# Small-head attention: heads paired on the 64-row halves of TensorE, separate score and trial banks, operands loaded in two parts

## What was changed

Only layers 2 and 3's attention and their operand layout change. A score pair is now two heads, one in rows 0 to 48, one in rows 64 to 112 of TensorE, into a two-bank PSUM tile, and one ScalarE instruction takes both. The diagonal mask of a score is split into two 64-row products for each head. Trials are one matmul of 48 rows each, without a mask matmul; VectorE adds the mask and reduces in one custom instruction (after a small memset). Trials, turned outputs and "late" outputs share three banks; there is one output bank. q and k are loaded in two parts, the first as soon as the last score that reads it is done. The first turn of a unit comes a few trials after its last trial; unit 0 starts its scores once the trials of half 0 are done, and takes the others in between, up to five a slot. A step of the values is weighed as a whole. The null value comes from an SBUF copy rather than by DMA.

```diff
-        ps = [s.ps(f"{tag}_ps{i}", [P, GRP]) for i in range(RING)]
-        pm = [s.ps(f"{tag}_pm{i}", [P, GRP]) for i in range(RING)]
-        po = [s.ps(f"{tag}_po{i}", [P, GRP]) for i in range(2)]
+        pairs = [s.ps(f"{tag}_pair{i}", [P, 2, GRP]) for i in range(2)]
+        banks = [s.ps(f"{tag}_bank{i}", [P, GRP]) for i in range(BANKS)]
+        po = s.ps(f"{tag}_po", [P, GRP])
...
 # trial, TensorE
-                    ins = nc.tensor.matmul(bank[:, 0:hi - lo], lhs, k[b][0:lead, 0, g, lo:hi], start=True, stop=not diag)
-                    if diag:
-                        ins = nc.tensor.matmul(bank[:, t * P - lo:hi - lo], ident_b[:, :], above_b[:, :], start=False, stop=True)
+                    ins = nc.tensor.matmul(bank[:, 0:hi - lo], q[b][rows, j, t // HT, t % HT * P:(t % HT + 1) * P],
+                                           k[b][rows, j, KEYS + lo:KEYS + hi], start=True, stop=True)
...
 # score, TensorE
-                        ins = nc.tensor.matmul(bank[:, lo - first:], k[b][0:terms[m], m, g, t * P:(t + 1) * P],
-                                               q[b][0:terms[m], m, half, g, lo - first:], start=m == 0, stop=m == NT - 1 and not diag)
-                    if diag:
-                        ins = nc.tensor.matmul(bank[:, lo - first:lo - first + P], ident_b[:, :], below_b[:, :], start=False, stop=True)
+                    for x in range(2):
+                        rows = head_rows(x, ROWS)
+                        ins = nc.tensor.matmul(pair[:, x, lo:], k[b][rows, j, KEYS + t * P:KEYS + (t + 1) * P], q[b][rows, j, half, lo:],
+                                               start=True, stop=not diag)
+                    for half_of in range(2) if diag else ():
+                        for x in range(2):
+                            rows = head_rows(x, 64)
+                            ins = nc.tensor.matmul(pair[:, x, lo:lo + P], halves_b[rows, 0, half_of, :], halves_b[rows, 1, half_of, :],
+                                                   start=False, stop=half_of == 1)
...
 # ScalarE
-                    nc.scalar.activation(e[st % E_RING][:, g, lo:], ps[n % RING][:, lo:], ACT.Exp, scale=scale).then_inc(exp_done, 1)
+                        nc.scalar.activation(e[e_at[st]][:, 2 * j:2 * j + 2, lo:], got[:, :, lo:], ACT.Exp, scale=scale).then_inc(exp_done, 1)
...
 # VectorE
-                    nc.vector.tensor_reduce(out=dst, in_=bank[:, 0:hi], op=ALU.max, axis=AX.X, negate=True).then_inc(trial_read, 1)
+                if kind == "max" and on_diagonal(m):
+                    j, t, part = what
+                    lo, hi = trial_keys(m)
+                    nc.vector.memset(mark[:, 16 + 2 * m + x:17 + 2 * m + x], 0.0)
+                    ins = nc.vector.tensor_tensor_reduce(
+                        out=dump[:, 0:hi - lo], in0=bank[:, 0:hi - lo], in1=above[:, GRP - (hi - lo):], scale=-1.0,
+                        scalar=neg_max_left[:, x, j, t % HT:t % HT + 1] if part else -MASKED, op0=ALU.add, op1=ALU.min,
+                        accum_out=neg_max[t // HT][:, x, j, t % HT:t % HT + 1])
+                elif kind == "max":
+                    j, t, part = what
+                    ins = nc.vector.tensor_reduce(out=neg_max_left[:, x, j, t % HT:t % HT + 1], in_=bank[:, :], op=ALU.max, axis=AX.X, negate=True)
...
 # order of TensorE's program
+                for n in range(NSLOT):
+                    score(i, b, n)
+                    for one in body_at[n] if before else first_at[n]:
+                        ...
+                            try_max(i, b, place[is_last][one], one, is_last)
+                    st = slots[n][0]
+                    of = (st - LAG) % NS
+                    ...
+                    if n in closes or not whole:
+                        if st >= LAG:
+                            weigh(i, b, of, parts)
```

More of the change, by code:

```diff
@@ L1003 @@
 class Heads:
+    G, J, OUT_ROWS = 4, 2, 32
+    MAX_ROW = 48
     def __init__(self, nc, tag, width, null):
         self.tag, self.width, self.null = tag, width, null
[L1008 to L1014, removed]
@@ L1022, in hold @@
-    def hold(self, s):
[L1025 to L1033, removed]
+        self.keys = SEQ + 2 * null
@@ L1548, in _, with stage_attend @@
                 take_out(last, 1, p)
[L1554 to L1572, removed]
+def stage_attend(c, h, scale):
+    nc, tag, G, J, W = c.nc, h.tag, h.G, h.J, h.width
+    KT, HT = SEQ // P, GRP // P
+    LOOPS = HEADS // G
+    KEYS = h.first_key
+    NULL, MAX_ROW, ROWS = KT, h.MAX_ROW, h.MAX_ROW + 1
+    LAG, E_RING, BANKS, DELAY = 2, 4, 3, 2
     steps = []
@@ L1576, in stage_attend @@
     NS = len(steps)
-    H0 = sum(1 for half, _ in steps if half == 0)
-    slots = [(st, g) for st, (_, t) in enumerate(steps) for g in range(1 if t == NULL else G)]
+    H0 = NS - sum(half for half, _ in steps)
+    slots = [(st, j) for st, (_, t) in enumerate(steps) for j in range(1 if t == NULL else J)]
     NSLOT = len(slots)
-    slot_end = [max(n for n, (s_, _) in enumerate(slots) if s_ == st) + 1 for st in range(NS)]
-    trials = [] if h.small else [("project", x, part) for part in range(2) for x in "qk"]
@@ L1584, in stage_attend @@
[L1584 removed]
+    first_slot = [slots.index((st, 0)) for st in range(NS)]
+    closes = {max(n for n, (at, _) in enumerate(slots) if at == st): st for st in range(NS)}
+    trials = []
     for half in range(2):
[L1586 to L1588 removed]
+        trials += [("max", j, t, part) for t in range(half * HT, (half + 1) * HT) for part in range(half + 1) for j in range(J)]
+        trials += [("null", half)] * h.null
+        trials += [("turn", half)]
@@ L1589, in stage_attend @@
     turn_at = [trials.index(("turn", half)) for half in range(2)]
[L1590 to L1598, removed]
+    NT = len(trials)
+    asked = [m for m in range(NT) if m not in turn_at]
+    assert len(asked) == NSLOT
+    own_at = {n: [m] for n, m in enumerate(asked[NSLOT - DELAY:])}
+    own_at[DELAY + 1] = [turn_at[1]]
@@ new lines, in stage_attend @@
+    body = [one for n in range(NSLOT) for one in body_at[n]]
+    last_body = [one for one in body if one[0] != "next"] + [("late", 1, 0)]
+    B = len(body)
+    HALF_1 = next(m for m in range(NT) if trials[m][0] == "max" and trials[m][2] >= HT)
+    LAST_A = max(n for n, (st, _) in enumerate(slots) if steps[st] == (1, HT - 1))
+    P0 = next(at for at, one in enumerate(body) if one[0] == "next")
+    M0 = B - P0
+    place = {is_last: {one: at for at, one in reversed(list(enumerate(of)))} for is_last, of in ((False, body), (True, last_body))}
@@ new lines, in stage_attend, with done_at @@
+    FIRST = 1 + next(at for at, one in enumerate(body) if one[0] == "next" and one[1] == turn_at[0])
+    waiting = [("early", at) for at in range(FIRST, B)] + body
+    normal = {one: n for n in range(NSLOT) for one in body_at[n]}
+    first_at = {}
+    for n in range(NSLOT):
+        first_at[n] = []
+        while waiting and len(first_at[n]) < 5 and normal.get(waiting[0], 0) <= n:
+            first_at[n].append(waiting.pop(0))
+    assert not waiting
+    def done_at(of, half, is_last):
+        return max((place[is_last and kind == "own"][kind, m, 1] - (B if kind == "next" else 0))
+                   for kind, items in (("own", own_at), ("next", next_at)) for ms in items.values() for m in ms if m in asked
+                   and (trials[m][1] if trials[m][0] == "null" else trials[m][2] // HT) == half)
@@ new lines, in stage_attend, with first_query @@
+    tiled = [st for st in range(NS) if steps[st][1] != NULL]
+    e_at = {st: n % E_RING for n, st in enumerate(tiled)}
+    e_at.update({st: E_RING + half for st, (half, t) in enumerate(steps) if t == NULL})
+    step_before = [next(m - NS if m >= st else m for m in (*range(st - 1, -1, -1), *range(NS - 1, st - 1, -1)) if e_at[m] == e_at[st])
+                   for st in range(NS)]
+    def first_query(st):
+        half, t = steps[st]
+        return 0 if t == NULL else max(0, t * P - half * GRP)
@@ new lines, in stage_attend @@
+        neg_max = [s.sb(f"{tag}_neg_max{half}", [P, 2, J, HT]) for half in range(2)]
+        neg_max_left = s.sb(f"{tag}_neg_max_left", [P, 2, J, HT])
+        max_rows = [s.sb(f"{tag}_max_rows{half}", [G * HT, P], BF16) for half in range(2)]
+        out_sb = s.sb(f"{tag}_out", [P, 2, GRP])
+        inverse = s.sb(f"{tag}_inverse", [P, 2, HT, G])
+        above = s.sb(f"{tag}_above", [P, GRP])
+        unused = s.sb(f"{tag}_unused", [P, BANKS, GRP])
+        halves = s.sb(f"{tag}_halves", [P, 2, 2, P])
@@ L1676, in trials_by @@
-        def trials_by(n):
-            start, end = (0.22, 1.18) if h.small else (0.04, 0.9)
-            passed = n // NSLOT + sum(slot_columns(m) + OVERHEAD for m in range(n % NSLOT + 1)) / sum(slot_columns(m) + OVERHEAD for m in range(NSLOT))
-            work = [trial_columns(m) + OVERHEAD for m in range(NT_ALL)]
-            due = (passed - start) / (end - start) * sum(work)
```

(123 more changed lines are left out.)

540 lines of the change are left out of this document (196 added, 344 removed).

## The computation

```python
# layer 2 (layer 3 is the same without rope and without the null key)
qs, ks = heads(x @ wq_sem, 4), heads(x @ wk_sem, 4)
qg, kg = rope(heads(x @ wq_geo, 4)), rope(heads(x @ wk_geo, 4))
v = heads(x @ wv, 8)
ks_full, kg_full, v_full = null key and null value put in front
scores = (qs @ ks_full.T + qg @ kg_full.T) * scale
scores = where(causal mask, scores, -1e9)
out = softmax(scores) @ v_full @ wo
```

## The kernel as it stood

| what | value |
|---|---|
| median of 3 runs | 2299.47 us |
| profiled execution: its own time, its span | 2304.71 us, 2303.1 us |
| exponentials of layer 2 (50 a unit) in 1500 to 1600 us | 137, so a unit in 36.5 us |
| exponentials of layer 3 (48 a unit) in 1900 to 2000 us | 144, so a unit in 33.3 us |
| score matmuls run (both layers) | about 1400 to 1700 and 1840 to 2130 us |
| PE, DVE, ACT busy over the whole span | 85%, 69%, 50% |
| TensorE clock granted in both stages once under way | 1.00 (its first 40 us in layer 2: 0.50 to 0.86) |
| layer 1's attention: start of one pair of 64-row matmuls of 256 columns (L1349) to the next pair (L1351) | 806.45 to 806.57 us |
| layer 1's attention: DVE custom reduce with mask, start to start, 128, 256, 384, 512 columns, no left part | 0.21, 0.35, 0.48, 0.61 us |

### Its profile

The page is one execution under the profiler, slowest core; times in us unless marked ns, Lnnn a source line. Parts: engine busy times, 40 slices in busy tenths (PEclk is TensorE's granted clock), DMA queues, the critical chain, the costliest instruction groups (busy, mean ns, idle before and its releaser), DMA issues. The chain is left out here.

```text
span 2303.1 us, 39037 instructions
## 1 busy us (share of the span) xinstructions
PE 1954.1 (85%) x12097; PEld 1216.2 (53%) x12097; DVE 1590.8 (69%) x3396; ACT 1152.6 (50%) x2099; POOL 761.9 (33%) x500
## 2 busy tenths in 40 slices
PE   6699999569999999999624369999986599998998
PEld 4267777336666666666412233444445334443776
DVE  5969999545555656565488667676737577774898
ACT  1055555236666666666412123666653246666554
POOL 0347776325565555555300020000014200000665
PEclk9999999779999999999857667999998689999999
DMA  1056666100000000000000041101032500110664
GB/s 41 0 128 145 151 144 144 42 3 1 3 2 2 0 2 2 0 2 0 11 0 0 9 140 19 30 17 24 14 67 48 145 15 15 28 28 2 154 150 104
DMA packets 56434, 105.48 MB, mean 46 GB/s; under 512 B 10132, under 2 KB 38324, under 8 KB 49192
## 3 DMA queue, kind: packets, MB, share of 16 engines
q1 hardware_dynamic: 55640, 103.76, 19.7%
q10 hardware_dynamic: 720, 0.79, 0.1%
HBM read 89.90 MB, written 14.55 MB: 45 GB/s over the span
## 5 line engine op out<-in xcount | busy, mean ns | idle before, releaser
L1306 POOL TENSOR_TENSOR a_e_lo_sb<-a_e_sb,a_e_hi_sb 128x1024 fp32r<-128x1024 f32 x192 | 351.5, 1835 | 325.6 <-ACT a_e_hi_sb L1448 323.8
L1989 ACT ACTIVATE a_e_sb<-a_ps 128x512 f32<-128x512 f32 (+3 forms) x784 | 343.9, 495 | 220.7 <-PE a_ps L1877 122.7
L2061 DVE TENSOR_REDUCE a_neg_max_sb<-a_pm 128x1 f32<-128x512 f32 (+3 forms) x768 | 382.1, 551 | 100.8 <-PE a_pm L1838 65.7
L989 POOL TENSOR_TENSOR e_hidden_sb<-e_prod_sb,e_share_sb 128x512 f32<-128x512 f32 x224 | 336.5, 1522 | 158.6 <-DVE e_prod_sb L953 124.4
L1836 PE MATMUL a_pm<-a_k_sb,a_q_sb 96*128 96x512 bf16 (+3 forms) x768 | 256.2, 351 | 26.5 <-DMA a_k_sb<-a_k_parts 22.4
L962 DVE TENSOR_TENSOR e_hid_lo_sb<-e_hidden_sb,e_hid_hi_sb 128x512 fp32r<-128x512 f32 x224 | 268.3, 1200 | 0.1
L1874 PE MATMUL a_ps<-a_q_sb,a_k_sb 97*128 97x512 bf16 (+3 forms) x768 | 246.1, 333 | 5.9 <-ACT a_e_sb L1989 5.4
L1463 ACT ACTIVATE a_e_sb<-a_ps 128x1024 f32<-128x1024 f32 x192 | 155.4, 809 | 174.8 <-PE a_ps L1359 174.8
L915 ACT ACTIVATE e_silu_sb<-e_pg 128x512 f32<-128x512 f32 x224 | 134.0, 598 | 197.5 <-PE e_pu L845 197.4
L1795 POOL COPY a_vv_sb<-a_v_sb 128x288 f32 (+1 forms) x16 | 7.1, 454 | 548.7 <-PE a_po L1905 478.8
L953 DVE TENSOR_TENSOR e_prod_sb<-e_pu,e_silu_sb 128x512 f32<-128x512 f32 x224 | 153.5, 685 | 26.0 <-ACT e_silu_sb L915 26.0
(11 more groups left out here) (332 smaller groups left out, 4003.7 us busy)
## 6 DMA issues: line engine op xcount, KB each, us to landing
e_share_sb<-e_shares SPq DMA_DIRECT2D x112, 512.0 KB, 6.3
e_gu_sb<-in_e_w SPq DMA_DIRECT2D x56, 128.0 KB, 5.4
a_q_parts<-a_q_part_sb SPq DMA_DIRECT2D x24, 256.0 KB, 3.3
a_q_sb<-a_q_parts SPq DMA_DIRECT2D x64, 96.0 KB, 3.1
e_dn_sb<-in_e_w SPq DMA_DIRECT2D x56, 64.0 KB, 6.0
a_k_parts<-a_k_part_sb SPq DMA_DIRECT2D x12, 256.2 KB, 4.0
a_k_sb<-a_k_parts SPq DMA_DIRECT2D x32, 96.1 KB, 3.3
a_k_parts<-a_k_part_sb SPq DMA_DIRECT2D x12, 256.0 KB, 3.7
```

The lines of the kernel that those rows point to most:

```text
L989: nc.gpsimd.tensor_tensor(hidden[:, g, :], prod[g % 2][:, :], share[par][:, columns(g)], ALU.mult).then_inc(hidden_done, 1)
L1306: nc.gpsimd.tensor_tensor(e_lo[slot][:, :, lo:], e[slot][:, :, lo:], e_hi[slot][:, :, lo:].bitcast(F32), ALU.subtract).then_inc(e_split, 1)
L1989: nc.scalar.activation(e[st % E_RING][:, g, lo:], ps[n % RING][:, lo:], ACT.Exp, scale=scale).then_inc(exp_done, 1)
L2061: nc.vector.tensor_reduce(out=dst, in_=bank[:, 0:hi], op=ALU.max, axis=AX.X, negate=True).then_inc(trial_read, 1)
```

## Timing with the edit

New time over old: 1.0082, so slower.

The changed kernel takes 2322.7 us (median of 4 runs, 2315.24 to 2324.6) against 2301.78 us before (4 runs): a ratio of 1.0082, interval [1.0059, 1.0106]. It was forecast at 2248 us and came out slower by 21 us. The profiled execution of it took 2315.24 us (span 2313.5 us), the quickest of the four, so that its trace holds 10.4 of the 20.9 us; only this execution has a trace.

The account below looks back on a forecast made before the run. VectorE was taken to set the pace of units in layers 2 and 3. Gains of 8 x 2.3 plus 8 x 4 = 50 us, taken from 2299, gave about 2248 us, range 2220 to 2284.

Parts of the forecast that it names:

- TensorE becomes light: Layers 2 and 3: trial masks go (1.8 us a unit) and scores of two heads run side by side.
- real work: TensorE's own work in a unit of layers 2 and 3, estimated to fall from 28 us to 20 to 22.
- VectorE's work stays at 27 to 30 us, a custom reduce costs 0.61 to 0.67 us: Layers 2 and 3: VectorE's work a unit, about 28 us before, hardly changes; reduce priced from layer 1 at 512 columns.
- Units of 31 us in layer 3 and 32.5 in layer 2: VectorE's work plus 2 us of waits, against 33.3 and 36.5 us before; 50 us won over 8 units each.
- strongest way to the other side: Lighter TensorE loses its clock in layers 2 and 3; half the units at half clock: 2340 us; slower by over 0.3%: 0.10.
- The early start of scores wins 3 us: Scores after half 0's trials shorten each stage's head by 10 to 15 us; VectorE's remaining trials leave 3 us.

## Afterwards

### Why the prediction was wrong

The main cause: with the change TensorE is granted half clock for a good part of both stages, and that takes back what the lighter work wins. (What such a clock costs one run shows: in the old kernel with its trials over 48 rows the same unit took 44.8 us at a clock of 1.00 and 65.8 us at 0.61.) (A unit is four heads of one batch row, 8 units a layer; trials are the matmuls from which VectorE takes the maxima.) In the ten units that can be cut out of the trace cleanly (units 1 to 5 of each layer) the mean clock fell from 1.00 to 0.89; at the start of the stages full clock comes 66 and 56 us after the first copy of the values instead of 34 and 38. Two sources were isolated. With the early start of unit 0's scores undone alone, the kernel fell from 2322.7 to 2308.95 us. With VectorE's plain reductions alone shortened, by 4.3 us a unit and with every TensorE instruction left as it was, it fell to 2275.45 us, and the mean clock in 200 us of layer 3 rose from 0.90 to 0.95.

The forecast and what came of it, by part of the stages (a gain of 4 us for each unit of layer 2 and 2.3 for each of layer 3; the 3 us for the early start are not in the sum, as 2299 less 50 is 2249):

| us won, both layers | forecast | measured |
|---|---|---|
| start of the stages to the end of unit 0 | 6.3 | -22.7 |
| units 1 to 5 | 31.5 | -1.9 |
| units 6 and 7 | 12.6 | 13.6 |

**"TensorE becomes light": right.** Scores of two heads did run side by side and the trial masks went. PE's modelled busy time of a layer 3 unit fell from 32.4 to 26.7 us at full clock. The 20 to 22 us of "real work" can't be read from it.

**"VectorE's work stays at 27 to 30 us, a custom reduce costs 0.61 to 0.67 us": about right.** It repeated after 0.62 and 0.68 us, and VectorE's busy time of a unit went from 25.5 to 26.4 us in layer 3 and from 26.1 to 27.3 in layer 2.

**"Units of 31 us in layer 3 and 32.5 in layer 2": this is the step that failed.** The sum was made at the full clock that the old profile showed, though the change took away work behind it. At a clock of 1.00 a unit took 31.2 us in layer 3 (33.5 before), and 34.6 in layer 2 (36.8 before; read with the early start undone, since no layer 2 unit of the changed kernel had a full clock). That is a gain of 2.3 and 2.2 us a unit, so the 4 us for layer 2 were too much by themselves, 8.7 us in five units. But the ten units ran at clocks of 0.81 to 1.00 and took 36.6 and 34.1 us on average. At the lengths seen at full clock they would have won 22.8 us; they took 24.7 us more than that (10.0 in layer 2 and 14.7 in layer 3) and came out 1.9 us slower than before. The 24.7 us are not all clock: two of the five layer 3 units also hold a standstill of TensorE of 2.3 and 2.4 us, which the unit at full clock does not have. The prediction named the lower clock as its strongest way to the other side, at 2340 us if half the units ran at half clock, and gave it a chance of 0.10.

**"The early start of scores wins 3 us": wrong.** The first exponential did come 8.5 us earlier in layer 2. But TensorE then stands still for 4.2 and 4.1 us until the maxima have come by DMA, threads up to five trials between two scores at half clock, and from its first exponential to its end unit 0 took 59.3 us instead of 35.3. The two starts of the stages lost 22.7 us. With nearly all trials ahead of the first score again they were back within 6.4 us of the old ones, about 3.5 of which are a later first trial, and the kernel was 13.7 us faster.

**Why the clock falls, as far as the runs show it.** In the loops it falls after idle time of TensorE that the kernel before did not have. The weight loads of the trials wait 4.7 us a unit in layer 2 and 7.4 in layer 3 for VectorE to free a bank, where it was 1.8 and 1.5; and once in two units TensorE stands still for 1.3 to 2.4 us behind a pause of VectorE. With the reductions shortened, the time at 0.50 in these ten units fell from about 75 to 38 us and their length by 28.7 us. Five layer 3 units at full clock account for 8 of these (5 x 1.6), and the 37 us less at half clock for at most 19, by my estimate (half of it); what layer 2 gains at full clock no two like units show. So VectorE's pace costs by itself and through the clock. Most of what was left at 0.50, 31 of 38 us, started at the standstills once in two units. No run removes them, and what VectorE pauses for is not shown. They come as often as the program's loop over two units turns round, which is a guess at the reason and no more.

Giving TensorE more to do also raised the clock in the layer 3 units, to 0.93 to 1.00 with the trials doubled and 0.96 to 1.00 with the weighing doubled, but a unit at full clock grew by 3.0 and 8.3 us, and these kernels took 2355.36 and 2418.99 us. At the start of the stages doubled trials hardly raised the mean clock (0.61 and 0.67 against 0.60 and 0.63) and made this part longer, 89.8 and 79.7 us instead of 81.9 and 74.2. The Trainium skill, "TensorE: Matmul & The Clock Gate", section "The HAM clock gate", says that the engine's clock is halved by default and that activity releases it. The trace agrees in that the clock is 0.50 after the waits for the load of k at the start of the stages (16.3 and 15.1 us) and falls to 0.50 at the standstills. But activity as a profile shows it did not release it: the clock stayed at 0.50 until after 1440 us with PE shown busy 4.1 to 5.0 us of every 5. The halved rows of its matmuls are one candidate. In the run made for it, the old kernel with its trials over 48 rows, the clock once stayed at 0.50 for 40 us with PE busy in all of them, which the old kernel never does in these units; but that run brought stalls of its own, 0.10 us at each change between a score and a trial, and so does not settle it.

What else stays open: the profiled execution carries 10.4 of the 20.9 us of the medians. The other three executions of the changed kernel were 5.6 to 9.4 us longer and have no trace; their granted clock over the whole span, 0.876 to 0.881 against 0.881, was hardly lower, so that the clock does not explain this part.

### What to carry to other kernels

When a change makes TensorE lighter, do not price the new units at the clock of the old profile alone: price them at both clocks and read in the trace what the engine will then wait for. Here a gain of 2.3 us a unit at full clock was paid back at an average clock of 0.9, and what helped was not more work for TensorE but less for VectorE, which it waits for. Look for the places where TensorE stands still for 1 us or more, even if they are rare: half of the time at half clock started at four of them. An earlier start of a pipeline is no gain if it leaves the engine waiting for a transfer and interleaves work that the paced engine must still do; measure the start of a stage to the end of its first unit, not to its first instruction.

### What the runs showed of the hardware that was not expected

Alternating between matmuls of 97 rows and of 48 rows costs about 0.10 us at each change: 0.32 us from start to start at 512 columns and full clock, where 97 and 96 rows take 0.22. The trace shows the weight load of the next matmul (0.09 us) starting with it and no longer 0.22 us ahead. In the kernel before, made so by one number, this was worth 8 us a unit and, with the clock, which fell as well in some units, 149 us in all (2450.68 against 2301.82 us). The Trainium skill, "TensorEngine Tiling (Array Packing)", section "Key Properties", says that a change of the tiling mode (from matmuls over the whole array to ones over half of its rows, say) drains the engine; this run agrees with that, with 0.10 us for it. Scores of 49 rows and trials of 48 rows next to each other show no such cost: 0.23 us in the changed kernel's trace.

```profile
1944.16 0.39 PE L1812 MATMUL a_pair<-a_q_sb,a_k_sb 49*128 49x512 bf16 x2
...
1944.39 0.51 PE L1777 MATMUL a_bank<-a_k_sb,a_q_sb 48*128 48x512 bf16 x2
```

A clock of 0.50 does not need an idle engine: in the old kernel with its trials over 48 rows it stayed there from 1560 to 1600 us with PE busy all the time. And each of the four standstills of TensorE in the changed kernel's units, 1.3 to 2.4 us, was followed by 7 to 10 us at 0.50.
